# Early routing steps and weight splits of a routed feed-forward kernel, in another order

**Profiler page.** One profiled execution on the slowest core, in us unless ns is written; L12 is line 12 of the kernel. 1 busy time (PEld: TensorE's weight loads), 2 busy tenths in 40 slices (PEclk: granted clock), 3 DMA queues, 4 the chain that ended last, 5 costly groups with the idle time before them and its releaser, 6 DMA issues.

```text
span 898.2 us, 20496 instructions
## 1 busy us (share of the span) xinstructions
PE 844.2 (94%) x6220; PEld 827.8 (92%) x6220; DVE 716.9 (80%) x1421; ACT 573.5 (64%) x1027; POOL 451.7 (50%) x427
## 2 busy tenths in 40 slices
PE   4986799999989999999999999999999999999995
PEld 4964799899989999999999999999999999988995
DVE  3793689799899877888888788788788878878885
ACT  5766666578867666555665655565565566677774
POOL 6963218553434335454554555455455455555453
PEclk9997999999999999999999999999999999999998
DMA  7794676953334434533452445253342524674762
GB/s 239 279 308 156 231 294 132 280 146 87 86 85 97 131 83 88 122 70 87 95 140 48 88 94 147 36 119 72 92 92 44 147 38 115 187 198 100 219 186 26
DMA packets 55097, 118.65 MB, mean 132 GB/s; under 512 B 7344, under 2 KB 33360, under 8 KB 54416
## 3 DMA queue, kind: packets, MB, share of 16 engines
q0 software_dynamic: 25632, 35.96, 23.3%
q1 hardware_dynamic: 25040, 69.48, 23.1%
q10 hardware_dynamic: 4384, 12.71, 4.1%
HBM read 91.34 MB, written 35.17 MB: 141 GB/s over the span
## 4 chain that ended last, share of the span: by engine, by line
PE 75%; DVE 8%; ACT 5%; issue 5%; DMA 3%; ACTq 1%; POOL 1%; DVEq 1%; SPq 0%; POOLq 0%
PE psum L1656 12%; PE psum L1657 12%; PE psum L1658 12%; PE psum L1670 11%; PE psum L1672 11%; PE psum L1671 11%; DVE w_lo L1400 2%; PE psum L1634 2%; DMA z_row<-z_rows,idx_get 2%; DVE h_lo L1461 1%; ACT h L875 1%; PE psum L1532 1%; ACT w_hi L805 1%; PE psum L1547 1%; PE psum L1548 1%
## 5 line engine op out<-in xcount | busy, mean ns | idle before, releaser
L875 ACT ACTIVATE h<-psum,b_all 128x384 f32<-128x384 f32 (+1 forms) x376 | 210.2, 559 | 240.3 <-PE psum L1658 226.0
L1670 PE MATMUL psum<-w_hi,h_hi 128*128 128x256 f32 x1056 | 296.4, 281 | 5.6 <-DVE h_lo L1461 5.5
L1671 PE MATMUL psum<-w_lo,h_hi 128*128 128x256 f32 x1056 | 296.0, 280 | 0.0
L1672 PE MATMUL psum<-w_hi,h_lo 128*128 128x256 f32 x1056 | 296.0, 280 | 0.0
L1656 PE MATMUL psum<-z_hi,w_hi 128*128 128x384 f32 (+1 forms) x752 | 250.7, 333 | 9.6 <-DVE z_lo L1406 5.6
L1400 DVE TENSOR_TENSOR w_lo<-raw,w_hi 128x1024 fp32r<-128x1024 f32 x190 | 232.1, 1222 | 25.7 <-ACT w_hi L805 24.7
L1657 PE MATMUL psum<-z_lo,w_hi 128*128 128x384 f32 (+1 forms) x752 | 245.3, 326 | 0.0
L1658 PE MATMUL psum<-z_hi,w_lo 128*128 128x384 f32 (+1 forms) x752 | 245.2, 326 | 0.0
L1461 DVE TENSOR_TENSOR h_lo<-h,h_hi 128x384 fp32r<-128x384 f32 (+1 forms) x376 | 200.8, 534 | 33.7 <-ACT h L875 21.6
L805 ACT ACTIVATE w_hi<-raw 128x1024 fp32r<-128x1024 f32 x190 | 200.7, 1057 | 16.4 <-PE psum L1672 15.1
L1670 PEld LDWEIGHTS psum<-w_hi,h_hi 128*128 128x128 f32 x1056 | 199.4, 189 | 7.2 <-DVE h_lo L1461 7.1
(11 more groups left out here) (238 smaller groups left out, 771.2 us busy)
## 6 DMA issues: line engine op xcount, KB each, us to landing
raw<-in_experts SPq DMA_DIRECT2D x96, 512.0 KB
x_buf<-in_xT SPq DMA_DIRECT2D x12, 512.0 KB, 8.6
z_rows<-z_all ACTq DMA_DIRECT2D x2, 2112.0 KB
d_rep<-d_rows SPq DMA_DIRECT2D x3, 1056.0 KB, 9.2
z_rows<-z_all SPq DMA_DIRECT2D x1, 2112.0 KB, 8.4
z_rows<-z_once SPq DMA_DIRECT2D x1, 2112.0 KB, 15.7
raw<-in_xT SPq DMA_DIRECT2D x4, 512.0 KB, 9.2
out<-y,idx_put POOLq DMA_INDIRECT x91
```

Of the source, the lines that this page charges most:

```text
L875: act.activation(h[c % NHP][:, 0:width], h_ps[c % n_h][:, 0:width], ACT.Relu, bias=b1_all[:, ds(e, 1), c]).then_inc(s_relu, 1)
L1670: pe.matmul(yp, hi, w2(w_hi, c), start=(c == 0), stop=False)
L1671: pe.matmul(yp, hi, w2(w_lo, c), start=False, stop=False)
L1672: ins = pe.matmul(yp, lo, w2(w_hi, c), start=False, stop=(c == HC - 1))
```

**Starting point.**

- median of three runs: 898.65 us
- the profiled execution: 899.98 us
- its span, first to last instruction: 898.2 us
- PE busy: 844.2 us (94%)
- DVE, ACT, POOL busy: 716.9, 573.5, 451.7 us
- mean granted PE clock: 0.986 of full speed

**Reference program.**

```
ys  = cond * 1/16
d   = rsqrt(einsum('bi,io->bo', ys*ys, w*w) + 1e-8)
z   = einsum('bsi,io->bso', x * ys[:,None,:], w) * d[:,None,:]
p   = softmax(z @ Wr + br);  keep the top 2 of 8, divide by their sum
out = x + sum_e p_e * (relu(z @ W1[e] + b1[e]) @ W2[e] + b2[e])
```

**Patch.** Seven edits, on five engines:

- **DVE, routing of the first half.** All eight groups of row one-hots are built on DVE, straight after `hot`; the columns follow them. `early_tables` (the early blocks' experts) goes behind `idx_early`. ACT builds none.
- **SP.** `load_d(4)` goes ahead of `store_z(0)`. Quarter 1 of the first weights is loaded when the last `w_f` is made, no longer when the last `x_s` is.
- **ACT.** All four `col_of` come after the copy of sample 28. `w_hi` of the first block's quarters 0 and 1 is made between the copies of samples 29 and 30, no longer after that of 31.
- **PE, first stage.** The first four `parts` come after sample 26 (were 28), the other four with `columns` and `table` after sample 28 (were 29). The first transposes wait for the copy of sample 30, and the first S0 for that of 31.
- **Early blocks.** Lag 3 in place of 2 (`LAG_WIDE`). The next block's quarter 0 goes from chunk 4 to chunk 5 (ACT) or 6 (DVE), quarter 1 from chunk 5 to the block's end, behind `z_hi` and `z_lo`. The first block transposes in chunk 4 (was 7).
- **Side steps.** DVE's steps stand after chunks 2, 4 and 5 (were 2, 6 and 7). Steps 42 to 59 are cut smaller and go to 62; some of ACT's and PE's side steps move a block or some chunks later.
- **Tail.** Transposes in chunk 4 (was 2).

```diff
-    LAG_TAIL = 3
+    LAG_WIDE = 3
-    EARLY_ACT = (6, 7)
-    AT_ROWS = HB + 8
-    AT_PARTS = HB + 12
+    AT_PARTS = HB + 10
+    AT_TABLE = HB + 12
+    AT_WEIGHTS = HB + 13
...
+            load_d(4)
             store_z(0)
-            load_d(4)
...
             sp.wait_ge(s_wf, HB * N_FOLD)
+            load_weights(0, 1)
             sp.wait_ge(s_xs, B * DC)
-            for k in range(1, NQ):
+            for k in range(2, NQ):
...
+                if b == AT_WEIGHTS:
+                    act.wait_ge(s_part, HG)
+                    expert_of(act, 0)
+                    seg_first = segment_of(act, 0)
+                    weights_hi(0, 0, seg_first, True)
+                    weights_hi(0, 1, seg_first, True)
+                if b == AT_COLUMN:
+                    for o in range(2):
+                        for a in range(2):
+                            col_of_of(0, o, a)
...
+            last(s_place)
+            for g in range(HG):
+                row_hot_of(0, g)
             full_blocks()
             first_column(0)
             for o in range(2):
                 beyond(0, o)
                 early_column(o)
-            last(s_place)
-            for g in EARLY_DVE:
-                row_hot_of(0, g)
...
-            TURN = {2: (1, 2), 6: (3, 4), 7: (5,)}
+            TURN = {2: (1, 2), 4: (3,), 5: (4, 5)}
...
-                    if c == (HC - 2 if fresh else 3):
+                    if c == (4 if fresh else 3):
                         take_weights(b + 1, False, tail)
-                    if c == (6 if tail else 4):
+                    if c == (6 if wide else 4):
                         weights_lo(b + 1, 0)
-                    if c == 5 and not tail:
+                    if c == 5 and not wide:
                         weights_lo(b + 1, 1)
...
-                if tail:
+                if wide:
                     weights_lo(b + 1, 1)
...
-                lag = LAG_TAIL if tail else LAG
+                lag = LAG_WIDE if tail or is_early(b) else LAG
...
-                    if c == (HC - 1 if fresh else 2):
+                    if c == (4 if fresh else 4 if tail else 2):
                         transpose_z(b + 1, tail)
```

More of the change, by code:

```diff
@@ L837, in second_half @@
                 if (b, c) == (6, 3):
-                    row_hot_of(2)
[L839 to L850, removed]
+                    row_hot_of(0)
+                if (b, c) == (6, 6):
+                    aways(1, 1, LATE_ACT[1], 0)
+                if (b, c) == (6, 7):
+                    aways(1, 1, LATE_ACT[1], 1)
+                if (b, c) == (7, 3):
+                    row_hot_of(1)
+                if (b, c) == (7, 6):
+                    aways(2, 1, LATE_ACT[2], 0)
+                if (b, c) == (7, 7):
+                    aways(2, 1, LATE_ACT[2], 1)
+                if (b, c) == (8, 3):
+                    row_hot_of(2)
                 if b in (8, 9) and c in (0, 2):
@@ L854, in second_half @@
                     partial_of(g + 1)
-                if b == 8 and c in (6, 7):
+                if b == 9 and c in (6, 7):
                     col_of_of(1, 0, c - 6)
-                if (b, c) == (9, 3):
+                if (b, c) == (10, 3):
                     for a in range(2):
@@ L861, in block_of_act @@
             def block_of_act(b, fresh, tail=False):
+                wide = tail or is_early(b)
                 width, n_h = (TBT, HPT) if tail else (TB, HP)
@@ L893, in block_of_act @@
                 z_hi_of(b + 1, False, width)
-                if tail:
+                if wide:
                     weights_hi(b + 1, 1, seg_next, False)
+            for b in range(HB, HB + NS - 1):
+                act.wait_ge(s_zps, b - NS + 1)
+                x_s_of(b)
+            for b in range(HB, B):
+                z_copy(b)
+                if b == AT_WEIGHTS:
+                    act.wait_ge(s_part, HG)
+                    expert_of(act, 0)
[6 more added lines that the diff above has]
+                            col_of_of(0, o, a)
+                if b + NS - 1 < B:
+                    act.wait_ge(s_zps, b)
+                    x_s_of(b + NS - 1)
+                if b == HB:
+                    exps(1)
+            act.wait_ge(s_bias, N_BIAS * 16)
             act.wait_ge(s_expert_bias, 2 * 16)
[L898 to L901, removed]
             z_hi_of(0, True)
@@ L1224, in _ @@
             partials(0)
-            early_tables()
             partials(1)
@@ L1605, in _ @@
                         parts(0, g)
-                if b == AT_PARTS + 1:
-                    columns(0)
+                if b == AT_TABLE:
                     for g in range(BG, HG):
                         parts(0, g)
+                    columns(0)
                     table(0)
@@ L1663, in second_product @@
                 pe.wait_ge(s_hlo, b * HC + c + 1)
+                if c == 0 and fresh:
+                    pe.wait_ge(s_zcopy, B - HB)
                 if c == 0 and not fresh:
```

88 lines of the change are left out of this document (31 added, 57 removed).

**Effect.** The kernel now needs 1.8% less time.

The changed kernel takes 883.47 us (median of four runs, 882.85 to 884.47); the kernel before took 898.67 (897.98 to 900.99) beside it. The ratio is 0.982, with a 95% interval of 0.9804 to 0.9835. The profiled execution took 883.57 us, 16.4 less than before, with a span of 881.7.

A forecast was written before the change was run, and what follows sets the result against it. PE was taken as the bound in loop blocks, with waits in early blocks, head and tail. Head -10.6, first block -1.3, early blocks -4.3, tail -0.8 sum to -17.0: 883.0 profiled, 881.7 median, range 873 to 890.

The forecast's parts named there:

- The head: Stretch up to the first F0: list at 75.9, F0 at 84.8 instead of 95.41, -10.6 us (-12.9 to -7.4).
- The columns: DVE's columns in the head, with POOL's weights nearly over: 4.0 us, bounds 3.4 and 6.4.
- The bounds of F0: Range for the first F0 in the head: 82.5 to 88.0, around 84.8.
- The rival in which DVE limits the head by late columns: Head: columns still beside POOL take 6.4, list 78.3, F0 88.0; total -13.8 us, 884.8; chance 0.12.
- The early `d`: Head: load_d(4) issued ahead of the store lands at 53.6 instead of 59.14; the store comes some 5 us later.
- PE's gap of 2.60 goes: Head: w_f of sample 24 is ready at 54.9, before PE asks at 58.07, with 3.2 us to spare.
- DVE beside POOL: Head, counterargument: if two of POOL's w_f block DVE's position steps, the list would come 2.5 us later.
- The first block: First block: -1.3 us of a 1.5 us excess, from PE's shorter wait before F0; bounds -1.5 and 0.
- The early blocks: Early blocks: 5.5 us of h_lo waits go, 1.2 of w_lo waits come, -4.3 us; bounds -7.9 and +31.7.
- With lag 3 a second product has one more chunk's time: Early blocks: 2.1 us more for each second product to get its h_lo, so the 5.5 us of waits go.
- the slower rival: Early blocks: w_lo of quarters 2 and 3 each come 1.22 us too late; total +11.1 us, 909.8; chance 0.05.
- The tail: Tail blocks: 5.2 us of row waits go, but w_lo of quarter 2 still holds F4; -0.8 us, bounds -5.2 and 0.

The follow-up runs named there:

- e4_tail2: The changed kernel with the tail's transposes back at chunk 2 instead of 4; 883.65 us.
- e2_d_behind: The changed kernel with the last piece of d put back behind the store in SP's queue; 884.10 us.
- e6_stores_apart: The changed kernel with the second of ACT's two late stores issued a block later; 880.84 us, ratio to the kernel before 0.9774.

**Why the prediction was right, point by point.**

- **The head (-10.6 against -10.9).** The list was forecast at 75.9 and came at 74.53, F0 at 84.8 and came at 83.62; with the executions' offset of 0.9 they are within 0.5. That the sum is so close is partly luck. Taken from `z` of sample 15, the one-hots ended 0.9 later than forecast (`col_i`, below). The columns took 2.9 us instead of 4.0, less than the lower bound of 3.4: the scan `ends` among them, which the forecast did not count, had lost 0.7 too (0.89 before, 0.17 now). The last `col_of` took 0.3 more, and from PE's `columns` to the list it was 1.85 instead of 2.5. PE's three samples took 6.96 for a forecast of 7.0, but 8.48 in `e4_tail2`, whose head is the same program. The bounds of F0 don't follow from the terms beside them: lists at 75.3 and 78.3 with the fastest and the slowest samples give 83.9 and 89.1, not 82.5 and 88.0. The rival in which DVE limits the head by late columns did not come.
- **The early `d`.** It came sooner than thought: forecast at 53.6, it was there by 51.92, where POOL starts the weights of sample 24 without a wait for `d`. The store behind it lands 12.2 us after its issue, where it took 8.4, so it pays 3.8 for a forecast of some 5.
- **What the sum did not say:** the edits of the head are not worth separate amounts. At F0, `d` alone gives 4.5 and taking it out costs 1.1; the order on DVE costs 5.7 to undo, `w_hi` 3.5. The step "PE's gap of 2.60 goes" came true and carried little, since in the new order PE waits for `col_of` anyway.
- **DVE beside POOL.** One step of the position stage became longer: `col_i` 1.22 us, where it took 0.28 with POOL standing still.

```profile
58.27 0.28 DVE L1115 TENSOR_SCALAR col_i<-ahead_i 128x256 int32<-128x256 int32 x1
```

The Trainium skill, "SBUF — State Buffer", section "Who interferes with whom", says that a `tensor_scalar` can contend with GpSimd when its operands allow a mode with two ports; the trace agrees with contention, for one step and 0.94 us, not for two and 2.5. With POOL waiting for its late `d` (`e2_d_behind`) the step takes 0.28 again, which is why the one-hots start sooner there.
- **The first block (-1.3 against +0.1).** This is the step that failed: "PE now comes out of a wait of about 1.4 instead of 4.03". It did, and the clock fell all the same: to 0.50 in the window from 84. In `e4_tail2` and `e6_stores_apart`, whose head and first block are the same program, the first block took 17.79 and 17.78, but F0 came 0.8 and 0.7 us later: the two stages must be read together. The end of the range that gives back nothing was the value.
- **The early blocks (-4.3 against -3.9).** The size came out, but for the most part by another mechanism. The waits for `h_lo` fell by 4.3 and those for `w_lo` came to 0.5 (I had 1.2). The prediction's step, "With lag 3 a second product has one more chunk's time", names the smaller part: lag 3 is worth 1.1 by the traces, 2.9 by the medians. 3.5 us went from block 8, which held 2.74 of the 5.5 us of `h_lo` waits, and they went with lag 2 too. There the rows point to the side steps: they are cut smaller, and ACT's `col_of` comes a block later. The list of edits has this, and the sum gave it no term. No run undid it alone, so this cause is read from the trace and from what the other runs rule out. Lag 3 without the weights' new places is a loss of 13.2 us, in the manner of the slower rival, though by ACT's wait for weight buffers and not by `w_lo` 2 and 3. And the wait of 1.2 that stayed was no matter of lags, but of a store's issue; block 3 had it before too (1.38).
- **The tail (-0.8 against -0.9).** The chain through `w_lo` of quarter 2 sets F4: of the 5.2 us of row waits 3.4 came back as waits for `w_lo` and 1.4 as waits for `h_lo`, and the two leave 0.84 a block where 0.82 was forecast. Undoing the edit showed +1.0.
- **The total.** The profiled execution was forecast at 883.0 and took 883.57: the first block's 1.4 too much, against the 0.9 by which this execution started sooner. The median was forecast at 881.7 and is 883.47, because the profiled execution of before lay 1.3 above its median and that of after 0.1.

**What to carry to other kernels.**

Two edits that take away the same wait are not worth the sum of what each gives alone, so a chain is worked out as a whole, to the last instruction that is late. A longer lag needs buffers that live longer: ask first who waits for the buffer that the lag holds, and move that work before the lag. Before one edit is given all the waits of a kind, look at what stands ahead of each: here half of them stood in one block and went with another edit. A wait removed ahead of another wait of the same engine in the same block is worth only what it is longer than the second.

**What was not expected of the hardware.**

The second of two stores from one engine's queue took 3.94 us to issue, with the engine's own work standing behind it, and 0.38 when it came 17 us later. The low clock behind PE's waits in the head came in two short stretches in one execution and in one long one in another, of the same program; the samples differ by 1.5 us and the first block by 1.2, the other way, and the sum by 0.4.
